# The last batch's rest layers as a sixth stream in the buffers of the ended preparation stream, with new instruction orders

**Profile.** One profiled execution on the slowest core, in us unless ns is written; L12 is line 12 of the kernel. 1 busy time (PEld: TensorE's weight loads), 2 busy tenths in 40 slices (PEclk: granted clock), 3 DMA queues, 4 the chain that ended last, 5 costly groups with the idle time before them and its releaser, 6 DMA issues.

```text
span 1122.3 us, 17500 instructions
## 1 busy us (share of the span) xinstructions
PE 1035.8 (92%) x6138; PEld 698.4 (62%) x6138; DVE 640.6 (57%) x2246; ACT 499.3 (44%) x1082; POOL 219.6 (20%) x314
## 2 busy tenths in 40 slices
PE   6889889798999999999999999999999999788878
PEld 4456555555576756766576757676676567457657
DVE  4534744565666666756675766755666653734343
ACT  1322723665257434754267525743366423333311
POOL 2113300412031213013031303031301101100110
PEclk8899989978998999989999999999999999779989
DMA  7154540513040300321040303022030100200000
GB/s 245 39 138 176 87 91 1 99 25 66 2 95 19 77 21 24 72 52 43 20 95 23 73 20 83 14 58 38 25 72 24 22 18 17 37 1 10 10 1 10
DMA packets 43446, 57.30 MB, mean 51 GB/s; under 512 B 4504, under 2 KB 39328, under 8 KB 39840
## 3 DMA queue, kind: packets, MB, share of 16 engines
q1 hardware_dynamic: 41152, 47.42, 19.5%
q10 hardware_dynamic: 2208, 8.78, 2.3%
HBM read 40.45 MB, written 13.89 MB: 48 GB/s over the span
## 4 chain that ended last, share of the span: by engine, by line
PE 79%; ACT 7%; DVE 6%; DMA 4%; issue 2%; SPq 1%; ACTq 0%; POOL 0%; POOLq 0%; DVEq 0%
PE bank L1495 10%; PE bank L1823 7%; PE bank L1346 6%; PE bank L1555 6%; PE bank L1355 6%; PE bank L1577 5%; PE bank L1834 4%; PE bank L1467 4%; PE bank L1612 3%; PE bank L1606 3%; PE bank L1558 3%; PE bank L1364 2%; ACT PT L766 2%; PE bank L1638 2%; PE bank L1767 2%
## 5 line engine op out<-in xcount | busy, mean ns | idle before, releaser
L766 ACT ACTIVATE PT<-bank 128x512 f32<-128x512 f32 x256 | 153.0, 598 | 198.3 <-PE bank L1558 138.0
L1555 PE MATMUL bank<-QA,KA 98*128 98x256 bf16 x512 | 120.4, 287 | 24.8 <-ACT PT L766 14.6
L1051 DVE CUSTOM_DVE_ANT_0 bank<-bank,maskb 128x256 f32<-128x256 f32 x256 | 101.7, 450 | 56.1 <-PE bank L1467 56.0
L1495 PE MATMUL bank<-w,xhT 128*128 128x512 f32 x256 | 128.4, 613 | 0.4 <-DVE x L1096 0.4
L1823 PE MATMUL bank<-xhBT,wi 128*128 128x256 f32 (+1 forms) x432 | 99.9, 367 | 4.7 <-DVE hT L1331 3.8
L1467 PE MATMUL bank<-KA,QA 96*128 96x256 bf16 x512 | 91.9, 286 | 10.5 <-DVE mx L1051 4.7
L1555 PEld LDWEIGHTS bank<-QA,KA 98*128 98x128 bf16 x512 | 47.0, 102 | 87.6 <-ACT PT L766 48.9
L1044 DVE TENSOR_REDUCE mx<-bank 128x2 f32<-128x512 f32 x128 | 82.2, 681 | 24.7 <-PE bank L1467 24.7
L1096 DVE SCALAR_TENSOR_TENSOR x<-bank,one,x 128x256 f32<-128x256 f32 x128 | 61.8, 483 | 58.8 <-PE bank L1495 56.0
L1823 PEld LDWEIGHTS bank<-xhBT,wi 128*128 128x128 f32 x432 | 70.5, 192 | 18.3 <-DVE hT L1331 7.8
L1577 PE MATMUL bank<-PT,vaug 128*32 128x256 f32 x1024 | 74.8, 405 | 1.6 <-ACT PT L766 1.6
(11 more groups left out here) (251 smaller groups left out, 2011.7 us busy)
## 6 DMA issues: line engine op xcount, KB each, us to landing
QA<-scratch SPq DMA_DIRECT2D x90, 128.0 KB, 3.9
scratch<-kparts SPq DMA_DIRECT2D x30, 192.0 KB, 2.5
KA<-scratch SPq DMA_DIRECT2D x15, 384.0 KB, 4.7
scratch<-qparts SPq DMA_DIRECT2D x30, 192.0 KB, 2.3
KA<-scratch SPq DMA_DIRECT2D x15, 256.0 KB, 5.4
wi<-ipack ACTq DMA_DIRECT2D x1, 2304.0 KB, 9.7
w<-pack ACTq DMA_DIRECT2D x1, 2169.0 KB, 13.0
xin<-x_in SPq DMA_DIRECT2D x8, 256.0 KB, 3.5
```

The source lines that it names most:

```text
L766: act.activation(PT[:, n % RING, :, :].rearrange("p t s -> p (t s)"), st_bank[:, :], ACT.Exp).then_inc(exp_s, 1)
L1051: last = dve.tensor_tensor_reduce(s, s, maskb[:, t, :], op0=ALU.add, op1=ALU.max, scale=1.0, scalar=-HUGE, accum_out=mx[:, i % 4, n % GH, ...
L1495: last = pe.matmul(bank[n % 2][:, :], xhT[:, kk, t * P:(t + 1) * P], W("exp0", KT)[:, kk, i * 512:(i + 1) * 512], start=(kk == 0), stop=(k ...
L1555: last = pe.matmul(st_bank[:, t * S:(t + 1) * S], KA[m][0:KM, v, t * P:(t + 1) * P], QA[m][0:KM, v, :], start=True, stop=(m == 0))
```

**Old kernel.**

- time, median of 3 runs: 1125.79 us (1118.30 to 1128.04)
- the profiled execution: 1124.15 us, span 1122.3 us, mean granted clock 0.944
- PE busy: 1035.8 us (92%), 42.5 us of it spins (L1843)
- DVE, ACT, POOL busy: 640.6 (57%), 499.3 (44%), 219.6 us (20%)
- chain that ended last: PE 79%, ACT 7%, DVE 6%, DMA 4%, issue 2%
- DMA: mean 51 GB/s

**Task.**

```python
x, ctx = (8, 256, 256), (8, 256, 256)
x = x + mha16(layernorm(x), ctx)                 # L0 attention, 16 heads
x = x + x_hat + expert[argmax(x_hat @ gate)](x_hat)
x = x + mha16_masked(layernorm(x), ctx)          # L1 attention, 16 heads, fixed mask
x = x + coupling_net(layernorm(x))               # L1 ffn: 3 cycles of a 4-layer net
x = x + linear_attention(layernorm(x), ctx)      # L2 attention
# from here on: "rest"
h = layernorm(x)                                 # L2 ffn
w, idx = top_k(softmax(h @ gate.T), 2)
x = x + h @ W_lin.T + b_lin + sum_k(w_k * ((h @ left[idx_k]) @ right[idx_k]))
q, k, v = layernorm(x) @ Wq + bq, ctx @ Wk + bk, ctx @ Wv + bv      # L3 attention
x = x + softmax(q @ k.T / 4 + (1 - mask) * -10000) @ v
h = layernorm(x)                                 # L3 ffn, hidden 768
x = x + (silu(h @ wg.T / 127) * (h @ wu.T / 127)) @ wd.T / 127
```

**Patch.** The code of rest takes its buffers, banks and semaphores from a `Lane`. The lane `stream` is the old one and does batches 0 to 6. A new lane `final`, letter `c`, does batch 7 in two halves: in PSUM it has bank 5 (`pb`) and bank 2, in SBUF the buffers that the preparation stream used (`kf`, `cin`, `xh0`, `xh0T`, both `ctxT`, both `xin`), free once (7, 1) is prepared. It reads the transposed context that preparation left in `ctxT`, so the load of the context and its four transposes are left out for batch 7. It no longer waits for batch 6's rest. Apart from that the matmuls, activations and vector instructions of the layers are the same.

All five strings of `TURNS` are new over their whole length. TensorE's has 104 `w` turns where it had 57 and 91 `z` turns where it had 61. After the last turn of `v` the old string has 73 turns of `b`; the new one has 30 of `b`, for batch 6, and 48 of `c`. Five turns of `c` (`k3`, `v3`, `r3`) stand ahead of it. The diff is cut: parts in which only the names change to those of the lane are left out.

```diff
--- before.py
+++ after.py
@@ -81,62 +82,92 @@
     "tensor":
-        "pwwppwwwpwpppppwwwpwwppsspwpsspsspvsssswwwswvssvvsvwwwvsswwvwwwvvvvpvvwpvpvvvpvpvvvwwwvvvvvwvwvpvwvv"
-        "ppwwswssssssssssssssssspwwwwwpbspsspbbssspsspsbbvbsspbsvspvvsspvbvsssspwwwpvpvvvbssvpvsvpsvsvvvvssvv"
...
-        "avbabvbvabvassbapbbvsspbbvvsvbavavsavvvvvvvbvvbvvsvvsvsvvvbsvbbvvssvssvbvbvbssssbasbbaassbabbasbbasb"
-        "bsabbaabbasababssbabbaabbabababbbbbsasasssasvsvbsvbvvssvsvvbbsbsvvvssvvvsvbzbvvvbvvvbvvvbvvbvvvzzzvv"
-        "bzbbazzzbbaaaabbaabbaaababazzzabbaaaaabaabaababababaaaabaababaabaabbzzzazzzzzzaaaaabzzzzzzbbbzzzzzzb"
-        "zzzzzzzbbbzzzzzzzbzbbbbzzzbbbzzzzzzbzbbbbbbbbbzbbbbzbbbbbbbbzbbbbzbbbbbb",
...
+        "pwwppwwwpwwwpppppwwwpwwpwwpsspwwpssppvssswswpsspvpvvsswspvspvwwsvswwvvvvwvvwwwwwwvwwwvvvvwwvvwvwwwvv"
...
+        "bbvvvsavbbvvaavsspbbasvvvvsspbbasvsvvsbbasvvvbbbbbbvvasbvbbvabbvabvvasvsaavvvvsvsvasvvvvsvvasvsvavvs"
+        "vssvsbvvsbsvvsvssvsvvbbbssvcvcvbvbbscssbacbbaacababbabbassbbsasasbbvsasbbsavsasbbvvssvbbbbbbvasbvabb"
+        "vvvbbvabvvssasvzazzvvvazzzzvvvzzzzzzvzzvvvzzzvvavavvavvzzzzzzzzzzzbzzabaaaaazzzzzzaazaazzbaabbaaaaaa"
+        "azaabaabbaazzzzaaabaazzabbaaaaazzzzzzzzbzzzbbbbaazaabbaabbczzbccbczzzzzzzczzzzzzzzzcccbbzzzczzbcccbc"
+        "bcccbbbczzzzccccczcccczcccczcccccccczcccczcccccc",
 }
...
-def weave(engine, prep, score, value, net, rest, early=iter(()), late=iter(())):
-    threads = {"p": prep, "s": score, "v": value, "a": net, "b": rest, "w": early, "z": late}
+@dataclass
+class Lane:
+    t: str
+def weave(engine, prep, score, value, net, rest, last, early=iter(()), late=iter(())):
+    threads = {"p": prep, "s": score, "v": value, "a": net, "b": rest, "c": last, "w": early, "z": late}
     for who in TURNS[engine]:
         next(threads[who], None)
-    for who in "psvab":
+    for who in "psvabc":
         for _ in threads[who]:
             pass
...
         s_bank, st_bank, pv_bank, ot_bank = bank[0:2], bank[2], bank[3], bank[4]
         ot_b16 = bank[4][:, :].bitcast(BF16)
         pb, la, lb = bank[5], bank[6], bank[7]
 
+        LAST = {
+            "pe": ["k3_ps", "v3_ps", "r3_ps", "turnB_ps", "rk_ps", "rk_ps", "rk_ps", "turnB_ps", "sc_ps", "p3T_ps", "o3_ps",
+                   "turnB_ps"] + HT * ["gu_ps"] + ["dn_ps"],
+            "act": ["k3_s", "turnB_s", "rk_act", "rk_act", "turnB_s", "p3_s", "p3T_s", "turnB_s"] + HT * ["sg_s"],
+            "dve": ["v3_s", "mr_s", "stats", "xh", "rk_dve", "rk_dve", "xb_new", "stats", "xh", "mx3_s", "xb_new", "stats",
+                    "xh"] + HT * ["hid_s"] + ["xb_new"],
+            "pool": ["rstd", "xbb_s", "rstd", "rstd"],
+        }
+        WHOLE = ("k3_ps", "v3_ps", "r3_ps", "k3_s", "v3_s", "mr_s")
+        STEP, WHO = {("m_in_s", 16, 0): 16}, {}
+        for who, steps in LAST.items():
+            done = 0
+            for i, name in enumerate(steps):
+                n = steps[:i + 1].count(name)
+                WHO[name] = who
+                for h in range(1 if name in WHOLE else T):
+                    done += 1
+                    STEP[name, n, h] = done
+
+        def at(L, name, b, n, h=0):
+            return nth(L.s[name], b, n) if L.t == "b" else STEP[name, n, h]
+
         def net_bank(h):
             return bank[1] if h else la
-
-        def rest_bank(h):
-            return st_bank if h else lb
 
         def hidden(b):
             return hT if b < B - 1 else PT[:, 0:HT // T, :, :].rearrange("p r t s -> p (r t) s")
-        dve_own = {t: sem(f"dve_{t}") for t in "psvab"}
-        pool_own = {t: sem(f"pool_{t}") for t in "psab"}
+        dve_own = {t: sem(f"dve_{t}") for t in "psvabc"}
+        pool_own = {t: sem(f"pool_{t}") for t in "psabc"}
+        last_did = {who: sem(f"last_{who}") for who in ("pe", "act", "dve", "pool")}
+        last_mask_in = sem("last_mask_in")
+
+        stream = Lane(
+            t="b", batches=range(B - 1), parts=[(0, 0, T)], bank=[lb], xhB=xhB, xhBT=xhBT, ctxTB=ctxTB, k3=k3, v3=v3, xbB=xbB,
+            p3=p3, sg=sg, p3T=p3T, twT=twT, mrow=mrow, rs=rs, sc=sc, r1=r1, r2=r2, r3=r3, pick2=pick2, m1=m1, m2=m2, tw=tw,
+            s={"cb_ps": cb_ps, "cb_t": cb_t, "k3_ps": k3_ps, "k3_s": k3_s, "v3_ps": v3_ps, "v3_s": v3_s, "turnB_ps": turnB_ps,
+               "turnB_s": turnB_s, "xbb_s": xbb_s, "xb_new": xb_new, "rk_ps": rk_ps, "rk_act": rk_act, "rk_dve": rk_dve,
+               "r3_ps": r3_ps, "sc_ps": sc_ps, "mr_s": mr_s, "mx3_s": mx3_s, "p3_s": p3_s, "p3T_ps": p3T_ps, "p3T_s": p3T_s,
+               "o3_ps": o3_ps, "gu_ps": gu_ps, "sg_s": sg_s, "hid_s": hid_s, "dn_ps": dn_ps, "m_in_s": m_in_s,
+               "stats": stats["b"], "rstd": rstd_s["b"], "xh": xh_s["b"]})
+        spare = xin[(B - 1) % 2]
+        small_at, at_col = {}, 0
+        for name, n in (("sc", E + E * R), ("tw", E * R), ("r1", E), ("r2", E), ("r3", E), ("pick2", E),
+                        ("m1", 1), ("m2", 1), ("rs", 1)):
+            small_at[name] = spare[:, 1, at_col:at_col + T * n]
+            at_col += T * n
+            if n > 1:
+                small_at[name] = small_at[name].rearrange("p (t e) -> p t e", t=T)
+        final = Lane(
+            t="c", batches=[B - 1], parts=[(h, h, h + 1) for h in range(T)], bank=[pb, st_bank], xhB=xin[B % 2], xhBT=xh0T,
+            ctxTB=ctxT[(B - 1) % 2], k3=kf, v3=cin, xbB=xh0, p3=xh0, sg=ctxT[B % 2], p3T=ctxT[B % 2],
+            twT=ctxT[B % 2][0:E * R, 0, :], mrow=spare[0:1, 0, :],
+            s={**{name: last_did[who] for name, who in WHO.items()}, "m_in_s": last_mask_in}, **small_at)
 
...
+            def last():
+                b = B - 1
+                sp.wait_ge(added, PLACE[b, 0] + 1)
+                sp.dma_start(final.mrow[:, :], mask_in[b:b + 1, :]).then_inc(last_mask_in, 16)
+                yield
+                for h, lo, hi in final.parts:
+                    sp.wait_ge(final.s["xb_new"], at(final, "xb_new", b, 3, h))
+                    sp.dma_start(out[b, lo * P:hi * P].rearrange("(t p) d -> p t d", p=P), XB[b % 2][:, lo:hi, :]
+                                 ).then_inc(stored, 16)
+                    yield
+
             def rest():
                 sp.dma_start(cinB[:, :, :], rows(ctx_in, 0)).then_inc(cb_in_s, 16)
                 sp.dma_start(mrow[:, :], mask_in[0:1, :]).then_inc(m_in_s, 16)
                 yield
-                for b in range(B):
-                    if b + 1 < B:
+                for b in range(B - 1):
+                    if b + 1 < B - 1:
                         sp.wait_ge(sc_ps, nth(sc_ps, b, 1))
                         sp.dma_start(mrow[:, :], mask_in[b + 1:b + 2, :]).then_inc(m_in_s, 16)
                         yield
                         sp.wait_ge(turnB_ps, nth(turnB_ps, b, 3))
                         sp.dma_start(cinB[:, :, :], rows(ctx_in, b + 1)).then_inc(cb_in_s, 16)
                         yield
-                    for h, lo, hi in parts(b):
-                        sp.wait_ge(xb_new, of(xb_new, b, 3, h))
-                        sp.dma_start(out[b, lo * P:hi * P].rearrange("(t p) d -> p t d", p=P), XB[b % 2][:, lo:hi, :]
-                                     ).then_inc(stored, 16)
-                        yield
+                    sp.wait_ge(xb_new, nth(xb_new, b, 3))
+                    sp.dma_start(out[b].rearrange("(t p) d -> p t d", p=P), XB[b % 2][:, :, :]).then_inc(stored, 16)
+                    yield
 
             sp.dma_start(xin[0][:, :, :], rows(x_in, 0)).then_inc(x_in_s[0], 16)
...
+            def norm_lane(L, b, n, h, lo, hi):
+                t = L.t
+                pool.wait_ge(L.s["stats"], at(L, "stats", b, n, h))
+                link(t, pool.tensor_tensor(veps[t][:, lo:hi], mv[t][:, lo:hi, 1], epsm[:, lo:hi], ALU.add))
+                pool.tensor_tensor(rstd[t][:, lo:hi], veps[t][:, lo:hi], powm[:, lo:hi], ALU.pow).then_inc(L.s["rstd"], 1)
+
+            def rest(L):
+                for b in L.batches:
+                    for h, lo, hi in L.parts:
+                        norm_lane(L, b, 1, h, lo, hi)
+                        yield
+                    for h, lo, hi in L.parts:
+                        if 0 < b < B - 1:
                             pool.wait_ge(dn_ps, nth(dn_ps, b - 1, 1))
-                        plus(xbB, XB[b % 2], "blin", xbb_s, lo, hi)
-                        yield
-                    for h, lo, hi in parts(b):
-                        norm_part("b", b, 2, h, lo, hi)
-                        yield
-                    for h, lo, hi in parts(b):
-                        norm_part("b", b, 3, h, lo, hi)
+                        plus(L.xbB, XB[b % 2], "blin", L.s["xbb_s"], lo, hi)
+                        yield
+                    for h, lo, hi in L.parts:
+                        norm_lane(L, b, 2, h, lo, hi)
+                        yield
+                    for h, lo, hi in L.parts:
+                        norm_lane(L, b, 3, h, lo, hi)
                         yield
 
             pool.memset(blank[:, :], 0.0).then_inc(blank_ready, 1)
```

(182 more changed lines are left out.)

340 lines of the change are left out of this document (169 added, 171 removed).

**Estimate beforehand.** The prediction took TensorE to be full in the middle, with room only at the ends. From 1125.8 us it subtracted gains of 4, 5 and 3 us and added 1 us, giving about 1115 us, between 1102 and 1129.

**After the run.** The kernel now needs 1.1% less time.

| | before | after |
|---|---|---|
| time, median of 13 runs | 1126.76 us (1118.30 to 1135.76) | 1114.46 us (1107.96 to 1119.11) |
| ratio | | 0.9892, 95% interval 0.9865 to 0.9918 |
| profiled execution, span | 1124.15 us, 1122.3 us | 1119.11 us, 1117.3 us |
| mean granted clock | 0.944 | 0.963 |
| PE busy, of it spins | 1035.8, 42.5 us | 1035.2, 60.9 us |

The account below looks back on a forecast made before the run.

Parts of the forecast that it names:

- In the middle nothing can be won by another order: Middle of the kernel: TensorE busy 97.97 of 100 us at granted clock 1.00, so reordering gains nothing there.
- First term: Net's third cycle, about 1049 to 1062 us: without rest 7's context work it takes 10 us, 4 us won.
- Second term: 950 to 1000 us: batch 6's rest may run beside batch 7's, bringing half of the idle time, 5 us.
- Third term: Start of the kernel: more spins and a higher clock there, an estimated 3 us won.
- The dependent rest of batch 7: From 1069.43 to 1119.7 us: 50 us of latency stays, or pays up to 2 us; 1 us taken.

**Why the prediction was right in size and wrong in its reasons.**

The main cause of the 1.1%, as far as the traces show it, is time at half clock in the steady batches of the kernel before. Three of its batches (2 to 3, 3 to 4 and 5 to 6) took 124.3, 123.4 and 123.3 us with about 10.2 us at half clock each, the one between them (4 to 5) took 119.2 us with none; the three together took 13.4 us more than three times 119.2 us. The changed kernel takes 119.1, 119.6, 118.8 and 119.7 us for the same four. Its gain in the traces is 0.8 us from the first score matmuls to batch 2's last expert matmul, 12.7 us from there to batch 7's, and 1.5 us behind it; the medians lie 12.3 us apart.

That half clock is what the old order pays is shown. In eleven stretches from batch to batch in five traces it took 118.9 to 119.3 us with no half clock, 120.0 and 120.2 us with 3.4 us of it, and 123.2 to 123.4 us with 10.2 us. It is not shown that the clock is the whole of the gain. From batch 2 to 5 the changed kernel has 6.8 us at half clock instead of 20.5 us, which at the old order's price of 0.4 us for each would be 5.5 us (an estimate); measured are 9.4 us. Nor is it the mean clock, which rose from 0.944 to 0.963: of the 44 us less at half clock behind that number 41 us lie behind batch 7's last expert matmul, where 1.5 us are gained.

- **The forecast** was 1115 us between 1102 and 1129; measured 1114.46 us. The sum came out right by luck: none of its three gains came where it was expected.
- **"In the middle nothing can be won by another order", since TensorE is busy 98% there at full clock.** This is the step that failed. It rested on one stretch, 600 to 700 us, which happened to have the full clock. In other steady batches the granted clock falls to 1.2 GHz for some 3 to 7 us at a time. Near 356, 482 and 725 us it falls among idle stretches of 0.2 to 1.0 us close to each other; near 520 and 762 us it falls with TensorE busy and no wait printed for 10 and 18 us, and what brings it down there is open. A table of busy shares hides all of it: 20 us with a mean clock of 0.83 still show TensorE busy for 17.9 and 18.4 us, as matmuls at half clock count as busy. With the new order in the first half alone the kernel took 1113.24 us (ratio 0.9906), almost the whole gain, and its two batches from 301 to 540 us took 8.9 us less than in the old order. That the clock has its part in this shows from batch 5 to 6, where both kernels run the old order: it takes 123.2 us with 10.4 us at half clock and 118.9 us with none.
- **The test by added work.** With eight matmuls of the old order done twice in each of batches 3 to 7, ahead of the idle stretches at which its clock fell, 5 us of added work made the old kernel faster (ratio 0.9959, interval 0.9924 to 0.9994). From batch 5 to 6 it took 119.1 us with no half clock, where the kernel before took 123.3 us with 10.2 us. The Trainium skill, page "TensorE: Matmul & The Clock Gate", says in its Part 1 that a gate halves TensorE's clock according to how busy the engine has been recently, and that its monitor runs freely and does not start with the kernel. The trace agrees: the same two idle stretches, 0.61 and 0.47 us, stand in batches 4 to 7 of the kernel before, and the clock falls at them in batches 4 and 6 only. In its Terms the same page of the Trainium skill prices throttled time at half of it; here 10.4 us cost 4.3 us in a steady batch, a little less than half.
- **First term, 4 us from the context work that leaves net's third cycle.** It did not come, and the 14.3 us before were not one cycle. For the first 128 tokens net's third cycle ended with the addition to the residual at 1058.82 us, 10.2 us after it began; the second had taken 10.1 us. From there the chain ran through 3.2 us of context work (to 1061.98 us) and 0.9 us of the layernorm of the linear attention, up to the transpose at 1062.88 us. So at most 3.2 us could be won, and behind the cycle. With the new buffers but the old order it took 13.8 us from the start of the cycle to that transpose instead of 14.3, since only the transposes of the context went. In the changed kernel it takes 16.4 us: batch 6's gated matmuls, put off by the new order, stand in its place, and TensorE waits 1.38 us for batch 6's hidden layer ahead of net's next transpose.
- **Second term, 5 us from the idle time of 950 to 1000 us.** The clock there rose from 0.73 to 1.00 and the idle time fell from 9.6 to 4.5 us, but from batch 7's last expert matmul to the end the traces show 191.3 us before and 189.8 us after. The old late order took 187.7 to 191.4 us in four other traces and 193.8 us in a fifth, so the new one is not shown to be shorter; it also holds 1076 matmuls there instead of 920. The new order of the second half alone, with the lane, gave a ratio of 0.9963, about a third of the gain. Against that, the lane and the new first half without the new late order gave 0.9952 where the whole change gave 0.9892, so the late order may be worth more than its own stretch shows.
- **Third term, 3 us from more spins at the start and a higher clock there.** With the new order and the 47 more spins at the start alone the kernel took 1123.11 us, ratio 0.9993: nothing. The clock of the first 300 us did not rise, 0.91 before and 0.90 with them.
- **The dependent rest of batch 7 stays at 50 us.** Right: 50.3 us before, 49.2 us after.

What stays open: the parts do not add up. With the lane the new first half gave nothing (0.9957 to 0.9952), with the old streams 0.9%. Two explanations are argued and not shown. Each change of order shifts everything behind it in time, and one place can gain and another lose the clock: with the step done twice the clock fell near 405 us, where it had not before. And in the traces of the two kernels that have both the lane and the new start, the first score matmuls wait 8.25 and 9.71 us for a transfer, in the other six traces 0.82 us at most.

**What to carry to other kernels.**

A TensorE that is busy for 98% of a stretch can still lose time there: read the granted clock beside the busy share, in windows of 5 to 20 us and over several periods, before calling a stretch full. Where the clock is lost, compare the same period of the same order with and without the loss, as here 123.3 and 119.2 us: that gives the price of the clock in this place. Where small waits lie close together in a TensorE-bound stretch, try to fill them. But do not price a change by the kernel's mean clock: most of its rise here lay in a stretch that gained 1.5 us.

**What the runs showed of the hardware.**

- The clock can fall with no long wait near: at idle stretches of 0.61 and 0.47 us within 1.7 us, where 6.8 us ran at 1.2 GHz (475 to 495 us, mean clock 0.83), and at 762.4 us after 18 us without a printed wait (755 to 775 us, busy 20.00 us, mean clock 0.91).
- The same instructions in the same order lose the clock in one batch and keep it in the next: 123.2 us and 119.3 us for neighbouring batches of the kernel before (5 to 6 and 4 to 5).
- Half clock does not cost the same everywhere. In the steady batches of the old order 10.2 us of it cost 4 us. From batch 7's last expert group (930.52 us) on, the kernel before took 86.8 us to a transpose at 1017.28 us; the same order behind a changed start had 6.8 us less at half clock there and took 85.9 us (929.21 to 1015.09 us). The middle of this stretch, the kernel before, then the one with the changed start:

```profile
965.00:995.00 30.00, 25.29 (x108) 14.17 (x108) 19.50 (x93) 8.25 (x16) 3.19 (x6) 0.54 0.01 1
```

```profile
965.00:995.00 30.00, 23.62 (x113) 13.37 (x114) 20.16 (x94) 9.33 (x18) 3.19 (x6) 0.66 0.00 1
```
